# Turning the second batch's rows by DMA of 16-bit words instead of TensorE, with the work parted and joined by ScalarE, GpSimd and VectorE

## The edit

The rows of batch 1 go the way of batches 2 and 3. ScalarE parts all four blocks after the gelus of the first expert; the sync queue issues the four transposing DMAs; GpSimd joins block 0, VectorE block 1 and ScalarE blocks 2 and 3. ScalarE then rounds two slices, runs the first gelu of the second expert, and rounds the other two. The logits of batch 1 move into the third hidden block of the second expert. VectorE subtracts the last part of the first expert's weights after the first weighing, and weighs ahead of the choice of experts. At the start the two gates are loaded into all 128 partitions by DMA, after the two small tables, instead of being spread by a matmul, and 22 products of ones take the place of ten transposes of the identity.

```diff
-    WARM = (30, 10, 9, 5)
+    WARM = (30, 22, 9, 5)
...
-        words = at("words", [P, TT, 2, D], U16, place[2])
-        words_T = at("words_T", [P, TT, 2 * KD, P], U16, place[3])
+        words_1 = at("words_1", [P, TT, 2, D], U16, 0)
+        words_T_1 = at("words_T_1", [P, TT, 2 * KD, P], U16, CTX)
+        words_2 = at("words_2", [P, TT, 2, D], U16, place[2])
+        words_T_2 = at("words_T_2", [P, TT, 2 * KD, P], U16, place[3])
...
-            return 1 < b < B
+            return 0 < b < B
+
+        def rounded_apart(b):
+
+            return b > 0 and by_dma(b + 1)
...
-                    sp.wait_ge(words_made, TT * (b - 2) + t + 1)
-                    if t == 0:
-                        at_least(sp, first_joined, 2 * (b - 2))
-                    sp.dma_start_transpose(words_T[:, t], words[:, t].rearrange("p g d -> p (g d)")).then_inc(words_turned[t], 16)
+                    sp.wait_ge(words_made, TT * (b - 1) + t + 1)
+                    if t == 0 and b > 2:
+                        sp.wait_ge(first_joined, 2 * (b - 1))
+                    sp.dma_start_transpose(words_T_of(b)[:, t], words_of(b)[:, t].rearrange("p g d -> p (g d)")).then_inc(
+                        words_turned[t], 16)
 
             sp.wait_ge(tiles_landed, TILES)
             load_x1(1)
+            turn_words(1)
...
             def join_first(b):
 
-                pool.wait_ge(hid_done, 2 * FC * (b - 1))
-                pool.wait_ge(words_turned[0], 16 * (b - 1))
-                wait_primed(pool, a2_ready, 2 * FC * (b - 1) + 2)
+                if b > 1:
+                    pool.wait_ge(hid_done, 2 * FC * (b - 1))
+                    wait_primed(pool, a2_ready, 2 * FC * (b - 1) + 2)
+                pool.wait_ge(words_turned[0], 16 * b)
                 to = joined[b % 2][:, :].bitcast(U16).rearrange("p (k s g) -> p g k s", k=KD, g=2)
                 for g in range(2):
-                    pool.tensor_copy(to[:, g, :, 0:P], words_T[:, 0, g * KD:(g + 1) * KD]).then_inc(first_joined, 1)
+                    pool.tensor_copy(to[:, g, :, 0:P], words_T_of(b)[:, 0, g * KD:(g + 1) * KD]).then_inc(first_joined, 1)
 
             for b in range(0, B - 1):
-                if by_dma(b + 1):
+                if rounded_apart(b):
                     round_w2(b)
-                    join_first(b + 1)
+                join_first(b + 1)
...
-                at_least(dve, h2T_done, KD * min(b, 2))
-                at_least(dve, words_made, TT * (b - 2))
+                at_least(dve, h2T_done, KD * min(b, 1))
+                at_least(dve, words_made, TT * (b - 1))
...
+            def join_second():
+
+                dve.wait_ge(words_turned[1], 16)
+                to = joined[1][:, :].bitcast(U16).rearrange("p (k s g) -> p g k s", k=KD, g=2)
+                for g in range(2):
+                    dve.tensor_copy(to[:, g, :, P:2 * P], words_T_1[:, 1, g * KD:(g + 1) * KD]).then_inc(second_joined, 1)
...
-            split_low(0, 0, 2)
 
             def batch(b, more):
-                joined_ahead = by_dma(b + 1)
                 dve.wait_ge(mix_ready, b + 1)
                 weigh(b, 0, 0)
+                if b == 0:
+                    split_low(0, 0, 2)
                 weigh(b, 0, 1)
                 split_low(b, 1, 0)
                 split_low(b, 1, 1)
-                if joined_ahead:
+                if rounded_apart(b):
                     split_low_last(b)
                 weigh(b, 0, 2)
-                if joined_ahead:
+                if rounded_apart(b):
                     split_low(b, 1, 2)
+                elif b == 0:
+                    ffn_normalise(1)
+                    split_low(0, 1, 2)
+                    join_second()
+                    split_low_last(0)
                 else:
-                    if more:
-                        ffn_normalise(b + 1)
                     split_low_last(b)
+                    split_low(b, 1, 2)
                 if more:
                     ffn_h_low(b + 1, t_ps, range(KD - 1))
                     sum_gates(b + 1)
                     ffn_h_low(b + 1, t_ps, [KD - 1])
                     scale_logits(b + 1)
-                if not joined_ahead:
-                    split_low(b, 1, 2)
                 if b > 0:
                     if more:
                         choose(b + 1)
                     weigh(b, 1, 0)
                     fold(b)
                 else:
+                    weigh(b, 1, 0)
                     choose(b + 1)
-                    weigh(b, 1, 0)
                     fold(b)
...
-            sc.dma_start(gates_in[:, 0:1], g_xattn.rearrange("(o n) -> o n", o=1)).then_inc(gates_here, 16)
-            sc.dma_start(gates_in[:, 1:2], g_ffn.rearrange("(o n) -> o n", o=1)).then_inc(gates_here, 16)
             sc.dma_start(gw_rows[:, :], gate_w).then_inc(gw_here, 16)
             sc.dma_start(b1_rows[:, MA:MA + F2], b1).then_inc(gw_here, 16)
+            sc.dma_start(gates_in[:, 0:1], g_xattn.partition_broadcast(P)).then_inc(gates_here, 16)
+            sc.dma_start(gates_in[:, 1:2], g_ffn.partition_broadcast(P)).then_inc(gates_here, 16)
...
-            sc.wait_ge(tanh_in, 1)
-            sc.activation(tg[:, :], z_ps[:, 0:2], ACT.Tanh).then_inc(tg_done, 1)
+            sc.wait_ge(gates_here, 32)
+            sc.activation(tg[:, :], gates_in[:, :], ACT.Tanh).then_inc(tg_done, 1)
...
                 split_high(b, 1, 0)
                 split_high(b, 1, 1)
                 gelu_of(b, 0, 1, chosen)
                 split_high(b, 1, 2)
-                if joined_ahead:
+                if b > 0 and more:
                     join_words(b + 1, [1])
                 at_least(sc, last_doubled, b)
                 gelu_of(b, 0, 2, chosen)
-                if joined_ahead:
+                if b == 0:
+                    part_words(1, range(TT))
+                if more:
                     join_words(b + 1, [2, 3])
-                    sc.wait_ge(words_joined, (TT - 1) * b)
-                    sc.wait_ge(first_joined, 2 * b)
-                if more:
+                    sc.wait_ge(words_joined, (TT - 1) * b + 2)
+                    sc.wait_ge(first_joined, 2 * (b + 1))
+                if b == 0:
+                    sc.wait_ge(second_joined, 2)
+                    ffn_h_high(1, t_ps, [0, 1])
+                    gelu_of(0, 1, ORDER[1][0], chosen)
+                    ffn_h_high(1, t_ps, [2, 3])
+                elif more:
                     ffn_h_high(b + 1, t_ps)
-                for c in ORDER[1]:
+                for c in ORDER[1][1 if b == 0 else 0:]:
...
-            def spread_gates():
-                pe.wait_ge(gates_here, 32)
-                pe.matmul(z_ps[:, 0:2], ones[0:1, :], gates_in[0:1, :], start=True, stop=True).then_inc(tanh_in, 1)
...
-            spread_gates()
-            warm_up(WARM[1])
+            for _ in range(WARM[1]):
+                pe.matmul(o_ps[3][:, 0:P], ones_h[:, :], ones_h[:, :], start=True, stop=True)
...
-            def transpose_h2(b, ks):
-                pe.wait_ge(h2_ready, TT * b + TT)
-                for k in ks:
-                    pe.wait_ge(h2T_lo_done, KD * b + max(k - 1, 0))
-                    for t in range(TT):
-                        last = pe.transpose(t_ps[k % 2][:, t * P:(t + 1) * P],
-                                            h2[:, t * D + k * P:t * D + (k + 1) * P], ident[:, :])
-                    last.then_inc(h2T_done, 1)
...
-            def hidden(b, s, between=None):
+            def hidden(b, s):
                 for n, c in enumerate(ORDER[s]):
                     k6 = s * FC + n
                     wait_primed(pe, gelu_done, 2 * FC * b + max(k6 - 1, 0))
                     for k in range(1 if b == 0 and k6 == 0 else 0, KD):
                         last = hidden_block(b, s, c, k)
-                        if between and n == 0 and k == 1:
-                            between()
+                        if b == 0 and s == 1 and n == 2 and k == 1:
+                            logits(1)
                     last.then_inc(hid_done, 1)
-                    if between and n == 0:
-                        logits(b + 1)
...
-                if b > 0:
-                    if more:
-                        logits(b + 1)
-                    hidden(b, 1)
-                else:
-                    transpose_h2(b + 1, (0, 1))
-                    hidden(b, 1, lambda: transpose_h2(b + 1, (2, 3)))
+                if b > 0 and more:
+                    logits(b + 1)
+                hidden(b, 1)
```

More of the change, by code:

```diff
@@ L191, in flamingo_kernel, with words_of, words_T_of @@
         x1_third = at("x1_third", [P, X1B], FP32, CTX + (2 * KD + FC) * S * 4)
-        words = at("words", [P, TT, 2, D], U16, place[2])
-        words_T = at("words_T", [P, TT, 2 * KD, P], U16, place[3])
+        words_1 = at("words_1", [P, TT, 2, D], U16, 0)
+        words_T_1 = at("words_T_1", [P, TT, 2 * KD, P], U16, CTX)
+        words_2 = at("words_2", [P, TT, 2, D], U16, place[2])
```

(32 more changed lines are left out.)

## The program it belongs to

```python
# stage 1: gated per-token expert choice; 4 contexts serve as Wg, Wu and Wd
h = layernorm(x)                              # x: (4, 512, 512) fp32
for e in range(4):
    g = silu(h @ ctx[e].T)
    y = (g * (h @ ctx[e].T)) @ ctx[e].T
    out = where(expert_ids == e, y, out)      # expert from the token's id
x = x + tanh(g_xattn) * out

# stage 2: for each of the 4 batches, the two best of 6 experts
h = layernorm(x)
logits = mean_over_rows(h) @ gate_W.T         # (4, 6)
vals, idx = top_k(softmax(logits), 2); vals /= vals.sum()
for each batch b and k in (0, 1):
    a = gelu(h[b] @ W1[idx[b, k]] + b1[...])  # 512 x 352
    eo[k] = a @ W2[idx[b, k]] + b2[...]
x = x + tanh(g_ffn) * (vals[0] * eo[0] + vals[1] * eo[1])
```

## The kernel as it stood

| | |
|---|---|
| median of 3 runs | 273.93 us (273.6 to 275.15) |
| the profiled execution | 273.8 us, span 271.9 us |
| busy share of the span | TensorE 98%, VectorE 78%, ScalarE 53%, GpSimd 43% |
| chain that ended last | TensorE 91%, VectorE 4%, ScalarE 2%, GpSimd 1% |
| first expert batch, output products of the second expert | from 166.30 us |
| twelve context transposes from 7.23 us / from 13.15 us | 2.77 us / 1.53 us |

### Its profile

One profiled execution on the slowest core, in us unless ns is written; L12 is line 12 of the kernel. 1 busy time (PEld: TensorE's weight loads), 2 busy tenths in 40 slices (PEclk: granted clock), 3 DMA queues, 4 the chain that ended last, 5 costly groups with the idle time before them and its releaser, 6 DMA issues.

```text
span 271.9 us, 4389 instructions
## 1 busy us (share of the span) xinstructions
PE 265.9 (98%) x1320; PEld 219.0 (81%) x1320; DVE 211.4 (78%) x452; ACT 145.0 (53%) x210; POOL 117.7 (43%) x176
## 2 busy tenths in 40 slices
PE   8999999999999999999999999999999999999995
PEld 8888888887888888888888876788788877888783
DVE  8598978988888899687788676999498784868064
ACT  4662522286666777685358043789175953444120
POOL 6367058536666656344724013831267211910010
PEclk9999999999999999999999999999999999999999
DMA  6772024256654986531881543995399704940004
GB/s 197 274 213 95 2 77 156 77 123 169 140 116 117 270 190 93 146 77 42 267 257 77 166 147 86 336 244 174 101 295 218 216 0 118 322 163 0 0 0 154
DMA packets 45282, 40.24 MB, mean 148 GB/s; under 512 B 25256, under 2 KB 33710, under 8 KB 45260
## 3 DMA queue, kind: packets, MB, share of 16 engines
q1 hardware_dynamic: 42048, 29.83, 40.8%
q0 software_dynamic: 3040, 9.98, 12.6%
q10 hardware_dynamic: 172, 0.15, 0.2%
HBM read 25.52 MB, written 9.19 MB: 128 GB/s over the span
## 4 chain that ended last, share of the span: by engine, by line
PE 91%; DVE 4%; ACT 2%; POOL 1%; issue 0%; DVEq 0%; ACTq 0%
PE bank L1357 39%; PE bank L1331 12%; PE bank L1333 12%; PE bank L1332 12%; PE bank L1348 3%; PE bank L1409 2%; PE bank L1544 1%; PE bank L1545 1%; PE bank L1299 1%; PE bank L1339 1%; PE bank L1512 1%; DVE x_even L998 1%; PE bank L1295 1%; POOL expo L593 1%; PE bank L1511 1%; DVE ctx_lo L809 1%
## 5 line engine op out<-in xcount | busy, mean ns | idle before, releaser
L1331 PE MATMUL bank<-w_lo,ctx_hi 128*128 128x512 f32 x80 | 31.3, 392 | 0.0
L1333 PE MATMUL bank<-w_hi,ctx_lo 128*128 128x512 f32 x80 | 31.2, 390 | 0.0
L1332 PE MATMUL bank<-w_hi,ctx_hi 128*128 128x512 f32 x80 | 31.1, 389 | 0.0
L1212 ACT ACTIVATE act<-bank,tables 128x512 f32<-128x512 f32 x16 | 11.0, 687 | 32.9 <-PE bank L1333 32.1
L1088 ACT ACTIVATE aT_hi<-bank 128x512 fp32r<-128x512 f32 x18 | 10.8, 598 | 25.3 <-PE bank L1348 25.3
L537 POOL DMA_INDIRECT x_ring<-in_x,get_rows x17 | 17.0, 999 | 15.4 <-DVE put_rows L751 11.2
L1331 PE MATMUL bank<-ctx_lo,w_hi 128*128 128x512 f32 x60 | 23.6, 393 | 0.0
L549 POOL DMA_INDIRECT x_scratch<-x_ring,put_rows x17 | 21.4, 1262 | 4.8 <-POOL x_ring L548 4.6
L1357 PE MATMUL bank<-ctx_hi,hT_hi 128*128 (+1 forms) x80 | 23.4, 414 | 0.1
L1332 PE MATMUL bank<-ctx_hi,w_hi 128*128 128x512 f32 x60 | 23.4, 390 | 0.0
L1333 PE MATMUL bank<-ctx_hi,w_lo 128*128 128x512 f32 x60 | 23.4, 389 | 0.0
(11 more groups left out here) (236 smaller groups left out, 687.6 us busy)
## 6 DMA issues: line engine op xcount, KB each, us to landing
raw_ctx<-in_ctx SPq DMA_DIRECT2D x4, 1024.0 KB, 7.7
w_raw<-in_L_ffn_W SPq DMA_DIRECT2D x8, 512.0 KB, 4.8
x_even<-x_scratch SPq DMA_DIRECT2D x8, 257.0 KB, 4.4
w_raw<-in_L_ffn_W SPq DMA_DIRECT2D x8, 256.0 KB, 3.8
w_raw<-in_L_ffn_W SPq DMA_DIRECT2D x4, 448.0 KB, 3.7
out<-x_even SPq DMA_DIRECT2D x7, 256.0 KB, 2.4
w_raw<-in_L_ffn_W SPq DMA_DIRECT2D x4, 384.0 KB, 5.7
x_odd<-x_scratch SPq DMA_DIRECT2D x4, 257.0 KB, 3.5
```

The source lines that it names most:

```text
L1212: sc.activation(act[:, c % 2, :], hid_ps[k % 2][:, :], ACT.Gelu, bias=b1_of(s, c, slice(0, P), chosen[s])).then_inc(gelu_done, 1)
L1331: pe.matmul(dst, s_hi, m_lo, start=first, stop=False)
L1332: pe.matmul(dst, s_hi, m_hi, start=False, stop=False)
L1333: return pe.matmul(dst, s_lo, m_hi, start=False, stop=last)
```

## Timing with the edit

Change in run time: +2.5%.

The kernel became slower: 280.6 us median against 273.76 us for the kernel before on the same chip, ratio 1.0248 (95% interval 1.0156 to 1.0339), that is about 6.8 us. The profiled execution has a span of 279.7 us against 271.9.

The account below looks back on a forecast made before the run. TensorE, busy 98% of the span, was taken to bound the kernel. The turning was to add 2.5 to 3.5 us and the start to save 0.8 us; forecast 276.2 us, range 273.6 to 278.2.

Parts of the forecast that it names:

- the forecast gain: At the start: an unbroken run of products brings full rate earlier, -0.8 us in the likeliest case.
- The early full rate: At the start: sixteen transposes up to the first routing matmul save about 1.6 us; the first rows may keep half.
- a chain of parting, DMA, joining and rounding: Batch 1's rows: last DMA lands at 161 to 162 us, TensorE stands about 4 us; net +2.5 to +3.5 us.
- the gelu that frees the bank: Before TensorE's third hidden block: ends near 164.8 us, while TensorE reaches the block at 160.8.
- The output products: Second expert, after VectorE's weighing: they start near 169 us, not at 166.3.
- The choice ahead of the fold: The choice of experts now stands ahead of the fold: up to 0.7 us more before the last block.
- The later subtractions: On VectorE: they change nothing much, since the output waits for the weighing beside them.
- The saved transposes: First expert batch: sixteen transposes leave TensorE, eight take about 0.9 us, so some 1.8 us leave the path.

## Review

### Why the prediction was wrong

**What was right.** Slower was forecast and slower it became, but 276.2 us with a range up to 278.2 was too low for 280.6. The change has two parts that do not depend on each other: the rows of batch 1 are turned by DMA, and at the start the gates are loaded by another DMA and products of ones take the place of transposes. The first part was forecast nearly right, the second with the wrong sign.

**The failed step: the start.** The forecast gave the start a gain of 0.8 us, because an unbroken run of products would bring TensorE's full rate earlier. It never asked when the gates land and what stands behind them, although the diff moves their loads. This is the main cause of the outcome: with the change at the start alone the kernel took 278.46 us, 1.5% or about 4.2 us more than before, out of the 2.5% of the whole. The 5 us between this and the forecast gain are more than the whole miss of 4.4 us. The gates, broadcast to 128 partitions and issued behind two tables, are there at 9.5 us instead of by 4.5. ScalarE takes its work in the order of the program, and behind the gates stand the Tanh, a table load of 1.28 us and then the context copies. So the first copy began at 11.26 us instead of 8.39, though its transposes had ended by 8.3 us, and with it TensorE, the routing and the first rows came later. With the Tanh and the table load moved behind six context copies and everything else of the start kept, the kernel took 273.58 us, ratio 1.0006 to the kernel before: the cost was gone.

How large each part is, is less certain than that both cost: the start alone cost 0.8 to 2.3%, the turning alone 0.4 to 1.3%. In the one profiled execution of the whole change the first transpose of h came 3.0 us later, and the stretch of batch 0 added 3.8 us.

**Why the gates are late.** Two things, about 2 us of the Tanh's start each. With only the order of the loads changed and one-row gates, the Tanh moved from 5.14 to 7.23 us and the kernel took 277.14 us, 1.1% more; there TensorE itself waited 2 us at the matmul that spreads the gates. With the broadcasts issued first, the Tanh started at 7.5 us and the kernel took 276.14 us, 0.6% more; there TensorE waited 2 us for the first context, which landed later. The queue that carries the gates and the two tables moved 28 packets in the first 20 us before and 312 after. The Trainium skill (DMA: Bandwidth & Descriptors, Queues, rings and completion order) says that each DMA engine takes turns between its queues, a packet at a time. The late one-row gates agree with small loads that get their turn late among large ones, as the DMA engines were 0.94 to 1.05 busy from 3 to 7.5 us there; no run here shows single turns. For the broadcasts this is not the whole: from 6 to 7.5 us in the kernel after the DMA engines were only 0.22 busy, and the gates had still not landed. What held them there stays open.

**The early full rate.** This part did what was forecast on TensorE, twelve transposes in 1.53 us instead of 2.77, and was worth little. Without the Tanh in front, the first routing matmul came 2 us earlier and the first h transpose 0.5 us. The rest was lost in VectorE's queue, where the statistics of the first rows stand behind subtractions of the contexts: those waited 2.2 us for ScalarE's copies, now behind the Tanh. 0.8 us was forecast, and the kernel's time did not move (ratio 1.0006). In the kernel after, TensorE stood still for 3.6 us behind those twelve transposes and then fell back to half rate, sixteen transposes in 3.06 us.

**The turning of batch 1.** Forecast were 2.5 to 3.5 us for a chain of parting, DMA, joining and rounding that ends after TensorE needs it. With the turning alone the kernel took 276.84 us, 0.85% or 2.3 us more than before, so the mechanism was right and the size slightly high. In that kernel's profiled execution the gelu that frees the bank ended at 164.8 us, as forecast, and TensorE waited 3.05 us for it where 4 were forecast (3.7 us in the kernel with both parts). Behind it two terms were off and partly cancelled, which is luck. The output products began at 170.5 us where 169 was forecast, because of the half rate told below. The choice ahead of the fold was to cost up to 0.7 us before the last block; instead TensorE's wait there shrank from 0.93 to 0.32 us. The later subtractions were put at nothing; one of them, of 1.75 us, now stands ahead of the second weighing, and the first expert's output products began 0.6 us later in this execution (148.78 for 148.21 us). The saved transposes, 1.8 us by the forecast's estimate, were paid back more than twice.

**A term left out.** In the kernel after, the wait left TensorE's granted clock at 0.50 (1.2 of 2.4 GHz) and the twelve matmuls of the third block started 0.43 us apart instead of 0.23, 2.4 us in that execution. With the turning alone, products of ones in the wait kept the clock at 1.00, and the stretch up to the output took 3.91 us instead of 5.71, though the kernel's median fell only from 276.84 to 276.46 us, as VectorE's weighing came later than TensorE. The Trainium skill (TensorE: Matmul & The Clock Gate, What's actually happening) gives these two levels and ties them to how busy the array was of late; the traces agree.

### What to carry to other kernels

Before moving a small load or an operation on it, look at what stands behind its consumer on that engine: here 4 us of lateness of four bytes became a wait of every copy behind the Tanh. Place such a consumer behind work that is ready. Issue small one-row loads that are needed early ahead of everything else; a broadcast to all partitions issued first delayed the first large load instead. Taking work off the bounding engine pays only if what replaces it ends before the place where that engine would wait; a wait there can cost once more in clock.

### What the runs showed that was not expected

- The place in a queue of two loads of four bytes, 0.7 to 0.9 us later in issue, was worth 2 us in landing and 2.9 us in the kernel.
- While the broadcasts ran, the large loads slowed down. The rows give GB/s in steps of 0.5 us over the first 20 us: the kernel before, the kernel after, the broadcasts issued first, and the one-row gates behind the tables.

```profile
GB/s 0 0 0 14 11 127 156 319 393 393 283 381 394 377 401 369 393 340 377 401 422 406 315 78 16 33 0 0 106 213 205 107 287 180 115 147 180 324 377 369
GB/s 0 0 0 38 71 77 156 352 389 319 356 348 49 33 131 344 386 398 406 414 418 377 389 381 328 176 57 8 0 0 0 0 131 254 172 82 279 189 102 156
GB/s 0 0 0 11 62 68 254 107 57 90 201 234 344 381 411 400 397 418 410 401 397 373 381 365 307 205 102 25 0 0 49 156 295 107 180 254 123 98 131 201
GB/s 0 0 0 41 74 57 158 368 392 381 332 389 373 414 397 373 393 397 365 406 414 401 205 16 20 0 0 0 0 33 0 0 123 213 213 156 238 164 131 180
```

  With the broadcasts behind the tables the rate sank to 33 to 131 GB/s from 6 to 7.5 us. Issued first, they sank it to 57 to 107 GB/s from 3.5 to 5 us, and the first context of 1 MB was awaited until 9.06 us, where its transposes began at 7.23 us before. With one-row gates there is no such dip. Why 128 pieces of four bytes do this, no run here shows.
- TensorE's rate rose while it ran only transposes: with the turning alone and its wait filled, the array, after products of ones up to 4.4 us, ran transposes only from 5.07 us on, and the first twelve of the contexts took 2.14 us, the next four, at 9.23 us, 0.60 us; before, four at 9.79 us had taken 0.88 us. The Trainium skill (TensorE: Matmul & The Clock Gate, Part 4: PE-mode transpose) says that transposes do not count as busy in the same way; here the measurement decides, and they did not keep the rate down.
